# Moving the level updates of k to VectorE, splitting scans, projections and the norm at the end of a token-mixing stage

**Profile.** The page is one execution under the profiler, slowest core; times in us unless marked ns, Lnnn a source line. Parts: engine busy times, 40 slices in busy tenths (PEclk is TensorE's granted clock), DMA queues, the critical chain, the costliest instruction groups (busy, mean ns, idle before and its releaser), DMA issues.

```text
span 490.7 us, 6468 instructions; the slowest of 8 cores (487.1 to 490.7 us)
## 1 busy us (share of the span) xinstructions
PE 479.7 (98%) x2524; PEld 404.3 (82%) x2524; DVE 313.5 (64%) x491; ACT 165.4 (34%) x264; POOL 61.3 (12%) x39
## 2 busy tenths in 40 slices
PE   6899999999999999999999999999999999999997
PEld 2478888888888888888888889998788887999997
DVE  1799989953645465364655789977785105586564
ACT  1352265453213222222142222433122130655441
POOL 0000000000000000000000002025131012384640
PEclk9899999999999999999999999999999999999999
DMA  8990164806420102402040201000000024355421
GB/s 213 304 325 25 58 190 127 228 20 180 143 87 24 63 0 61 155 0 68 20 163 9 85 1 60 1 1 0 1 0 1 1 86 173 130 171 215 168 91 43
DMA packets 27549, 45.30 MB, mean 92 GB/s; under 512 B 1536, under 2 KB 16384, under 8 KB 27264
## 3 DMA queue, kind: packets, MB, share of 16 engines
q1 hardware_dynamic: 27520, 44.90, 29.0%
HBM read 39.13 MB, written 5.77 MB: 91 GB/s over the span
## 4 chain that ended last, share of the span: by engine, by line
PE 90%; DVE 4%; DMA 3%; issue 1%; SPq 1%; ACT 0%; DVEq 0%
PE mix_pj L1228 9%; PE ffn_gate L509 6%; PE ffn_down L533 6%; PE ffn_gate L510 6%; PE ffn_lin L509 6%; PE ffn_down L534 6%; PE ffn_lin L510 6%; PE ffn_down L535 6%; PE ffn_lin L511 6%; PE ffn_gate L511 6%; PE mix_row L1228 3%; PE mix_lv L1311 3%; DMA ffn_wide<-in_ww 2%; PE ffn_down L470 2%; PE ffn_lin L918 2%; PE ffn_lin L917 2%
## 5 line engine op out<-in xcount | busy, mean ns | idle before, releaser
L712 DVE TENSOR_TENSOR x<-x,ffn_down 128x512 f32<-128x512 f32 x64 | 43.3, 685 | 21.0 <-PE ffn_down L535 20.5
L1228 PE MATMUL mix_pj<-xt,mix_w 128*128 128x256 f32 (+1 forms) x336 | 56.1, 320 | 0.0
L614 ACT ACTIVATE ffn_silu<-ffn_gate 128x512 f32<-128x512 f32 x32 | 19.1, 598 | 97.0 <-PE ffn_gate L511 97.0
L1228 PEld LDWEIGHTS mix_pj<-xt,mix_w 128*128 128x128 f32 x336 | 47.5, 190 | 3.9
L1212 POOL MEMSET mix_r<- 128x1024 f32 x2 | 1.8, 954 | 298.3 <-DVE x L712 298.3
L697 DVE TENSOR_TENSOR ffn_wide<-ffn_silu,ffn_lin 128x512 f32<-128x512 f32 x16 | 11.0, 686 | 31.9 <-issue 16.0
L1547 DVE TENSOR_TENSOR mix_r<-mix_r,mix_decay 64x256 f32<-64x256 f32 x32 | 18.4, 576 | 12.1 <-PE mix_lv L1311 11.4
L509 PE MATMUL ffn_gate<-xt,wb 128*128 128x512 f32 x64 | 25.4, 397 | 0.0
L533 PE MATMUL ffn_down<-ffn_wb,ffn_hid_hi 128*128 128x512 f32 x64 | 25.0, 391 | 0.0
L509 PE MATMUL ffn_gate<-xt,ffn_wb 128*128 128x512 f32 x64 | 25.0, 390 | 0.0
L510 PE MATMUL ffn_gate<-xt,wb 128*128 128x512 f32 x64 | 24.9, 389 | 0.0
(11 more groups left out here) (214 smaller groups left out, 1192.3 us busy)
## 6 DMA issues: line engine op xcount, KB each, us to landing
raw<-in_w1g SPq DMA_DIRECT2D x16, 512.0 KB, 5.1
raw<-in_w3g SPq DMA_DIRECT2D x16, 512.0 KB, 6.0
raw<-w2p SPq DMA_DIRECT2D x14, 512.0 KB, 6.3
ffn_fly<-in_w2t SPq DMA_DIRECT2D x4, 1024.0 KB, 8.9
w2p<-ffn_flown_out SPq DMA_DIRECT2D x8, 384.0 KB, 4.2
x<-in_x SPq DMA_DIRECT2D x4, 512.0 KB, 11.0
ffn_wide<-in_wxt SPq DMA_DIRECT2D x4, 256.0 KB, 6.7
ffn_wide<-in_ww SPq DMA_DIRECT2D x4, 256.0 KB, 8.0
```

The source lines that it names most:

```text
L614: nc.scalar.activation(silu[:, h, :], gate[h][:, :], ACT.Silu).then_inc(silu_done, 1)
L712: nc.vector.tensor_tensor(tile, tile, down[t][:, :], ALU.add).then_inc(added, 1)
L1228: last = nc.tensor.matmul(psum, lhs[a][:, kk, lcols], rhs[e][:, kk, rcols], start=(i == 0), stop=(i == len(steps) - 1))
```

**Old kernel.**

| what | value |
|---|---|
| time, median of 3 runs | 491.51 us (491.41 to 491.93) |
| profiled execution: its time, its span | 492.69 us, 490.7 us |
| PE, DVE, ACT, POOL busy in the span | 98%, 64%, 34%, 12% |
| PE and DVE busy, 300 to 340 us | 39.78 and 32.20 of 40 us |
| PE and DVE busy, 340 to 346 us | 5.13 and 5.92 of 6 us |
| PE and DVE busy, 346 to 404 us | 57.03 and 25.78 of 58 us |
| PE and DVE busy, 404 to 420 us | 15.76 and 9.14 of 16 us |
| L1208, POOL, one update of k, 128x256, x14 | 672 / 868 / 1493 ns (min, median, max) |
| L1420, PE, the products without use, x22 | 5.7 us busy |
| L1487, ACT, high part of y, 128x512 | 598 ns |

**Task.**

```python
def ffn(x, W1, W2, W3):
    hidden = silu(x @ W1.T) * (x @ W3.T)          # 512 -> 2048
    return fwht(hidden) @ W2.T                    # 2048 -> 512
def attn(x):                                      # 8 heads of 64
    xn = layernorm(x) * gamma + beta
    w = sigmoid(xn @ Wx @ Ww + bw); k = xn @ Wk; v = xn @ Wv; r = sigmoid(xn @ Wr)
    for t in tokens:
        state = (1 - w_t)[:, None] * state + k_t[:, None] * v_t[None, :]
        y_t = r_t @ state
    return y @ Wout
x = x + 0.5 * ffn(ln(x)); x = x + attn(ln(x)); x = x + 0.5 * ffn(ln(x))   # x: (2, 1024, 512)
```

**Modification.** GpSimd's updates of k go to VectorE, between the update of r and the product of the totals; GpSimd's one subtraction for the low part of Wout becomes eight of 128x256 that start as soon as the high part is there. The scan is done in two parts, the first one slot earlier. ScalarE copies the two state sums before it casts the next weights, and casts and y parts alternate. The output projection writes column halves, tile 0's halves side by side; residual and statistics follow by halves. The first guess of the inverse root takes one operation in place of two. Tile 0 is normalized on ScalarE from a scale and a bias. The products without use go from 13, 5, 4 to 12, 1, 2. New semaphore declarations are left out.

```diff
     NEWTON = 3
-    GUESS = 4
+    GUESS = 3
...
-    def statistics(self, x, j):
-        self.then(self.nc.vector.bn_stats(self.sh.stats[:, j, :], x[:, j, :]))
+    def statistics(self, x, j, piece=0, pieces=1):
+        d = slice(piece * D // pieces, (piece + 1) * D // pieces)
+        self.then(self.nc.vector.bn_stats(self.sh.stats[:, pieces * j + piece, :], x[:, j, d]))
         self.stats_done[j] = self.done
-    def aggregate(self, j):
+    def aggregate(self, j, pieces=1):
         self.dve.wait_ge(self.step, self.stats_done[j])
-        self.then(self.nc.vector.bn_aggr(self.sh.mv[:, j, :], self.sh.stats[:, j, :]))
+        src = self.sh.stats[:, j, :] if pieces == 1 else self.sh.stats[:, pieces * j:pieces * (j + 1), :]
+        self.then(self.nc.vector.bn_aggr(self.sh.mv[:, j, :], src))
...
         vector, var, y, t, half = self.nc.vector, self.var, self.y, self.t, self.half
-        if i == 2:
-
-            self.ready(1)
-        else:
-            self.ready()
+        if i != 1:
+
+            self.ready(i == 2)
         if i == 0:
...
         elif i == 1:
-            op = vector.tensor_scalar(half, var, -0.5, None, ALU.mult)
+            op = vector.tensor_scalar(half, self.variances, -0.5 * self.scale, -0.5 * self.shift, ALU.mult, ALU.add)
         elif i == 2:
-            op = vector.tensor_scalar(t.bitcast(I32), var.bitcast(I32), 1, None, ALU.logical_shift_right)
-        elif i == 3:
-            op = vector.tensor_scalar(y.bitcast(I32), t.bitcast(I32), -1.0, float(MAGIC), ALU.mult, ALU.add)
+            op = vector.tensor_scalar(y.bitcast(I32), var.bitcast(I32), -0.5, float(MAGIC), ALU.mult, ALU.add)
         elif (i - self.GUESS) % self.per_newton == self.per_newton - 1:
...
-            act.wait_ge(before.out_done, OT)
+            act.wait_ge(before.out_done, 2 * OT)
             high_part(0, 2)
...
     U = NPAIR // 2
-    IDLE_PRODUCTS = (13, 5, 4)
+    IDLE_PRODUCTS = (12, 1, 2)
     Q = 2 * OT
...
         sum_banks = (state_bank, kt_bank)
+        out_halves = ((pj[0], kt_bank), (pj[1], state_bank))
         yb = lv
...
         next_xn_ready = sem("next_xn_ready")
...
         next_transposed = sem("next_transposed")
...
         def gpsimd(pool):
-            def update_k(u, g):
-
-                m = LEVELS[g - 1]
-                n = TC // (2 * m)
-                pool.wait_ge(lv_done, L * u + g + 2)
-                if g > 1:
-                    pool.wait_ge(k_updated, (len(LEVELS) - 1) * u + g - 1)
-                    pool.wait_ge(totalled, (len(LEVELS) - 1) * u + g - 1)
-                else:
-                    pool.wait_ge(proj_used, 3 * u + 3)
-                right = decay[:, u, OFF[g - 1]:OFF[g - 1] + TC // m].rearrange("p (n two) -> p n two", two=2)[:, :, 1:2]
-                left = k[:, u, :].rearrange("p (n two m) -> p n two m", two=2, m=m)[:, :, 0, :]
-                nc.gpsimd.tensor_tensor(left, left, right.to_broadcast([P, n, m]), ALU.mult).then_inc(k_updated, 1)
-
             pool.wait_ge(before.added, TPC * 2 * NG)
...
                 nc.gpsimd.memset(part, 0.0).then_inc(cleared, 1)
-            for s in range(SLOTS):
-                u, l = divmod(s, L)
-                if 2 <= l < L - 1:
-                    update_k(u, l - 1)
-                if s == L - 1:
-                    pool.wait_ge(wo_hi_ready, 1)
-                    nc.gpsimd.tensor_tensor(w_lo[WO], wo_raw, w_hi[WO], ALU.subtract).then_inc(wo_ready, 1)
+            pool.wait_ge(wo_hi_ready, 1)
+            for kk in range(KD):
+                for half in range(2):
+                    cols = slice(half * D // 2, (half + 1) * D // 2)
+                    last = nc.gpsimd.tensor_tensor(w_lo[WO][:, kk, cols], wo_raw[:, kk, cols], w_hi[WO][:, kk, cols],
+                                                   ALU.subtract)
+            last.then_inc(wo_ready, 1)
             for m, (raw, hi, lo) in enumerate(group0):
...
-            def out_proj(j, u):
+            def out_proj(j, i, u):
                 pe.wait_ge(yt_ready, u + 1)
-                if u == 0 and j == 0:
+                if (j, i, u) == (0, 0, 0):
                     pe.wait_ge(wo_ready, 1)
                     pe.wait_ge(key_used, 2 * NPAIR)
-                cols = slice(j * P, (j + 1) * P)
+                cols, d = slice(j * P, (j + 1) * P), slice(i * D // 2, (i + 1) * D // 2)
                 for kk in (2 * u, 2 * u + 1):
                     for n, (a, e) in enumerate(((0, 0), (0, 1), (1, 0))):
-                        last = nc.tensor.matmul(pj[j][:, :], yt[a][:, kk, cols], (w_hi[WO], w_lo[WO])[e][:, kk, :],
+                        last = nc.tensor.matmul(out_halves[j][i][:, d], yt[a][:, kk, cols], (w_hi[WO], w_lo[WO])[e][:, kk, d],
                                                 start=(kk == 0 and n == 0), stop=(kk == NPAIR - 1 and n == 2))
...
             def next_transposes(j):
-                pe.wait_ge(next_xn_ready, j + 1)
+                pe.wait_ge(next_xn_ready if j == 0 else second_xn_ready, 1)
                 pe.wait_ge(v_left, NT)
...
             state_outputs(1)
-            for j in range(OT):
+            for u in range(U):
+                for i in range(2):
+                    out_proj(0, i, u)
+            for i in range(2):
                 for u in range(U):
-                    out_proj(j, u)
+                    out_proj(1, i, u)
...
                     key_tokens(*KT_AT[s])
+            for u in range(U):
+
+                act.wait_ge(state_done, u + 1)
+                nc.scalar.activation(state[:, 2 * u:2 * u + 2, :], sum_banks[u][:, 0:2 * P], ACT.Copy).then_inc(state_ready, 1)
             for m, (raw, hi, lo) in enumerate(group0):
...
                 nc.scalar.activation(hi, raw, ACT.Copy).then_inc(group_hi, 1)
-            for u in range(U):
-
-                act.wait_ge(state_done, u + 1)
-                nc.scalar.activation(state[:, 2 * u:2 * u + 2, :], sum_banks[u][:, 0:2 * P], ACT.Copy).then_inc(state_ready, 1)
-            for u in range(U):
-                y_high(u)
+                y_high(m)
+            act.wait_ge(scaled_by, 1)
+            nc.scalar.activation(xn[:, 0, :], sh.x[:, 0, :], ACT.Identity, bias=sh.small[:, 3, 0:1],
+                                 scale=sh.small[:, 1, 0:1]).then_inc(next_xn_ready, 1)
             for j in range(OT):
...
                 if g < len(LEVELS):
+                    if g > 1:
+                        dve.wait_ge(k_updated, (len(LEVELS) - 1) * u + g - 1)
+                    else:
+                        dve.wait_ge(proj_used, 3 * u + 3)
+                    left = k[:, u, :].rearrange("p (n two m) -> p n two m", two=2, m=m)[:, :, 0, :]
+                    nc.vector.tensor_tensor(left, left, total[:, :, 1:2].to_broadcast([P, n, m]),
+                                            ALU.mult).then_inc(k_updated, 1)
                     nc.vector.tensor_tensor(decay[:, u, OFF[g]:OFF[g] + n], total[:, :, 0], total[:, :, 1],
...
-            def scan(p):
-
-                dve.wait_ge(proj_used, use_of["decay", p, 1] + 1 - keys_before[use_of["decay", p, 1]])
-                if p == 0:
+            def scan(p, c):
+
+                dve.wait_ge(proj_used, use_of["decay", p, c] + 1 - keys_before[use_of["decay", p, c]])
+                if p == 0 and c == 0:
                     dve.wait_ge(history_loaded, 16)
                     nc.vector.tensor_copy(behind[:, 0:1], in_history[:, 0:1])
+                elif c == 0:
+
+                    dve.wait_ge(key_used, 2 * p)
                 else:
-
-                    dve.wait_ge(key_used, 2 * p)
-                nc.vector.tensor_tensor_scan(behind[:, 1:HIST], kh[p % 2][:, 0:HIST - 1], in_history[:, 1:HIST],
-                                             in_history[:, 0:1], ALU.mult, ALU.mult).then_inc(scanned, 1)
+                    dve.wait_ge(scanned, 2 * p + 1)
+                at = (0, HC[0].stop, HIST - 1)
+                here, there = slice(at[c], at[c + 1]), slice(at[c] + 1, at[c + 1] + 1)
+                first = (in_history[:, 0:1], behind[:, HC[0].stop:HC[0].stop + 1])[c]
+                nc.vector.tensor_tensor_scan(behind[:, there], kh[p % 2][:, here], in_history[:, there],
+                                             first, ALU.mult, ALU.mult).then_inc(scanned, 1)
...
                 dve.wait_ge(proj_done, use + 1)
-                dve.wait_ge(scanned, p + 1)
+                dve.wait_ge(scanned, 2 * p + 1 + c)
                 nc.vector.tensor_tensor(kh[p % 2][:, HC[c]], behind[:, HC[c]], pj[use % 2][:, 0:HN[c]],
...
                         key_scaled(FILL[s])
+                    if FILL[s][0] == "decay" and FILL[s][2] == 1:
+                        scan(FILL[s][1], 0)
                     if FILL[s][0] == "v" and OT <= FILL[s][1] < OT + NPAIR:
-                        scan(FILL[s][1] - OT)
+                        scan(FILL[s][1] - OT, 1)
             for u in range(U):
...
-            def residual(norm, j):
-                dve.wait_ge(out_done, j + 1)
```

(42 more changed lines are left out.)

**After the run.** The kernel now needs 0.54% less time.

The changed kernel takes 0.9946 of the time before, with a 95% interval of 0.9927 to 0.9965: from 491.51 us, that is 2.65 us less (1.7 to 3.6), about 488.9 us. Only runs without a slowed die are compared, and stages are read only on cores of a die that was not slowed, since in many runs of either kernel a die's granted clock was 0.94 or less and its cores took some 20 us more or still longer.

A forecast was written before the change was run, and what follows sets the result against it. TensorE was taken to set the time, busy 39.78 of 40 us in mixing, so only its waits and filler could be won. Levels 0.9 + state copy 0.2 + end of mixing 1.0 + start 0.1 = 2.2 us; 489.3 us, range 488.2 to 490.8.

The forecast's parts named there:

- the cut subtraction gives 0.9 us back: Between the levels of mixing: GpSimd's subtraction in eight pieces can't hold VectorE so long, so TensorE's 0.9 us key wait goes.
- k on VectorE costs nothing between levels, since r gets faster by as much, but a few short fills are tight, +0.5 us: Between the levels: r and k together 1.26 us against 1.18, within the 1.68 us short fill; interference in one or two, +0.5 us.
- The feared case: Between the levels: all 14 k updates of 0.42 us delay TensorE, 5.9 us, giving 494.7 us; slower overall had chance 0.06.
- the split scan halves the wait of 1.0 us: Between the levels: the shorter second scan takes back half of TensorE's 1.0 us wait for an update of r.
- copying the state sooner gives 0.2 us: Before the state outputs: one ScalarE wait goes, -0.2 us.
- the end of mixing gives 1.0 us: End of mixing: halves start 0.4 us earlier, less VectorE work takes 0.6 us out, tile 0 stays ahead of tile 1; -1.0 us.
- the one-operation guess gives 0.1 us at the start: At the kernel's start: the first guess of the inverse root saves perhaps 0.1 us.

**Why the prediction was right, and where its steps were off.**

Forecast were 489.3 us and 2.2 us less; about 488.9 us and 2.65 us less (1.7 to 3.6) were measured.

**The main cause.** The gain is three separate ones, each shown by a kernel with that part alone. First, 0.85 us between the levels, where TensorE's stretch of projections fell from 102.4 to 101.6 us. Its source is GpSimd's long subtraction: with only that cut into eight pieces, and nothing else changed, the stretch took 101.3 us, since a VectorE product of four columns beside it took 0.57 us in place of 4.42. The rest of the work between the levels, k on VectorE and the halved scan, gave nothing on top as it stands, since the stretch with all of it is 0.3 us longer than with the cut alone. Whether moving k pays by itself was not run; with the halved scan worth 0.5 us, the cut and the halved scan without the move would come to an estimated 101.3 - 0.5 = 100.8 us, against 101.0 us for the best kernel with k on VectorE. Second, 0.95 us from the output projection to the second feed-forward, 11.2 in place of 12.1 us with the end of mixing changed alone. Third, the gap ahead of the state outputs: 0.2 or 0.3 us on 14 and 0.6 to 2.0 us on 12 of 26 cores with the old order of ScalarE, and 0.2 us on all 28 with the new one, 0.5 us less in the mean. A shorter norm at the start of the kernel adds 0.3 us, and the second feed-forward gives 0.1 back: 0.85 + 0.95 + 0.5 + 0.3 - 0.1 = 2.5 us. This is the sum for an average core; the time is that of the slowest one, whose gap and start vary from run to run.

**Step: the cut subtraction gives 0.9 us back.** Right in kind; it gave 1.1. The wait of 0.9 us for a scaled key vanished. VectorE had not been slow in itself: it was held for as long as GpSimd's one instruction ran, the product of four columns until 344.51 us, the subtraction until 344.50. The Trainium skill (SBUF — State Buffer, "Who interferes with whom") says that a VectorE instruction with two SBUF inputs contends with a GpSimd instruction that reads SBUF, that the shared pair of ports is an exclusive lock, and that the order of issue decides who blocks; the 4.42 us of a four-column product behind a subtraction of 4.76 us agree with that.

**Step: k on VectorE costs nothing between levels, since r gets faster by as much, but a few short fills are tight, +0.5 us.** This price was set too low; it came to about 1.1 us. The durations were right: an update of k took 0.42 us, and both halves of r fell from 1.18 to 0.85 us with GpSimd quiet. But the forecast set r and k together, 1.26 us, against the 1.68 us of a short fill, the 12 products of 256 columns that TensorE does between some levels. The update of r starts 0.28 us after the fill, and without a wait the next level starts 1.56 us after it, so r and k, ready after 1.58 us, leave no slack. TensorE lost 0.2 us at the tenth level of each of the two groups for that reason, and 0.7 us at one level where GpSimd's pieces ran beside the updates. With the pieces started behind the tenth level this last loss shrank to 0.2 us and the stretch from 101.6 to 101.0 us. The feared case, every update in front of TensorE, did not come: a long fill (12 products of 512 columns, 3.0 to 3.1 us in the timeline) hides it.

**Step: the split scan halves the wait of 1.0 us.** Right in kind; 0.8 us of it went in place of 0.5. After the change TensorE waited 0.2 us there; with the scan whole again 0.7 us, and the stretch took 102.1 us. So the halved scan gave 0.5 us of the 0.8, and the rest came with an earlier start of the scan, 0.1 us after the level ahead of it in place of 0.3. The net of these three steps, 0.9 us forecast and 0.85 measured, owes its closeness to luck: 0.5 us more gained and 0.6 us more paid than forecast.

**Step: copying the state sooner gives 0.2 us.** This term was too small, with 0.5 us in the mean. It was read from one core, the slowest, where the copy stood behind the same two casts and transfers, but TensorE came 3 us later and so waited only 0.1 us. On core 0 of the same execution TensorE waited 1.1 us, because ScalarE waited first for a transfer and then worked through two casts. Over all profiles the old order cost up to 2.0 - 0.2 = 1.8 us on a core.

**Step: the end of mixing gives 1.0 us.** Measured 0.95. Two parts of its reasoning failed. The output projection in 48 products of 256 columns took 0.2 us longer than in 24 of 512, which the sum didn't have. And tile 0, normalized on ScalarE in 0.82 us, was forecast to stay ahead of tile 1; instead it is on the chain: TensorE waits 0.2 us for it, and then does tile 1's transposes right behind tile 0's.

**Step: the one-operation guess gives 0.1 us at the start.** Small, and low: the first norm's chain of small operations, from the first of them to the normalization, took 2.18 us in place of 2.45. The first product of mixing came at 294.5 us in the median over 32 cores with the shorter guess and at 294.9 over 22 without, but transfers spread it by 4 us, so the 0.3 us rests on the chain.

**What to carry to other kernels.**

A long GpSimd instruction held VectorE's two-operand work here for its whole length: look for a tiny VectorE instruction with a duration of microseconds, and cut the GpSimd one into pieces, placed where no update on TensorE's path runs. Try the small edit alone first: the cut by itself shortened the stretch by 1.1 us, the whole change between the levels by 0.85. When work moves into a fill, count from the fill's start to the start of what comes next, and not by the fill's length. Never put work that waits for a transfer ahead of work that TensorE is waiting for on the same engine, even if the profiled core shows no wait: compare the stage on all cores. When a change has several parts, lengths of stages taken core by core settle to 0.1 us what the times of the whole program here left open by 1 us either way.

**What the runs showed of the hardware.**

- GpSimd's 128x2048 subtraction took 4.76 us in one instruction and 6.1 us as eight of 256 columns with VectorE active meanwhile. VectorE's time beside it fell: the four-column product, 0.16 us with GpSimd idle, took 4.42 us beside the one and 0.57 us beside the pieces.
- With 128x128 weights and fp32r operands, products of 512 columns followed each other in 227 ns and products of 256 columns in 120 ns: two of the narrower take 240 ns, 6% more for the same work. From the first product of the output projection to the next group, 24 of the wider took 5.7 us and 48 of the narrower 5.9 us.
- ScalarE's Identity with a scale and a bias for each partition took 0.81 us on 128x512 f32 from SBUF, its copy from PSUM of the same size 0.60 us.
